# Sorted experts: six places for result rows and return addresses instead of three, VectorE's routing steps behind the products, the last sums shared with ScalarE

## The chip, the cores and the metric

The kernel runs on one core of a Trainium2 chip. The metric is the device time of one execution in microseconds (us), taken as the median over several runs. The core has five engines with instruction streams of their own: TensorE (PE, matrix products into PSUM banks), VectorE (DVE), ScalarE (ACT), GpSimd (POOL) and SyncE (SP). They meet only at semaphores. SP and POOL issue DMAs, which 16 DMA engines carry out; the ones that SP issues stand in queue q1, the indirect ones that POOL issues in queue q0.

## The reference, cut to what matters

The program is a decoder of two layers with six stages on `x` of shape (8, 256, 128), all in float32. The change lies in the third stage alone, a mixture of experts on 2048 tokens with 128 channels:

```python
def _swiglu(flat, gate_w, up_w, down_w):
    g = flat @ gate_w.T
    up = flat @ up_w.T
    return jax.nn.silu(g) * up @ down_w.T
out = _swiglu(flat, shared_gate, shared_up, shared_down)
probs = jax.nn.softmax(flat @ router_w.T, axis=-1)
top_vals, top_idx = jax.lax.top_k(probs, TOP_K)                 # TOP_K = 2
top_vals = top_vals / (top_vals.sum(-1, keepdims=True) + 1e-09)
combine = jnp.sum(jax.nn.one_hot(top_idx, E_ROUTED) * top_vals[..., None], axis=1)
for e in range(E_ROUTED):                                       # 7 experts, hidden width 512
    routed = routed + combine[:, e:e + 1] * _swiglu(flat, routed_gate[e], routed_up[e], routed_down[e])
return (out + routed).reshape(orig_shape)
```

The stage reads the layer norm of `x_res`, and its output is added to `x_res`.

## The kernel before, in words

`experts_stage` sorts the 4096 pairs of token and expert by expert, so that each expert sees only its own tokens. It goes in four steps.

*Routing.* TensorE turns the normed tokens (`xn_t`) and forms the router's logits. VectorE finds the two best experts per token (L1478 to L1495), TensorE counts with two products (L1632, L1634), and VectorE works out for each pair a place in a sorted list (`place_i`, L1500 to L1515), then the expert of each group of 256 places (`w_row`, L1517 to L1521, semaphore `owners_ready`) and the two shares of each token (`share`, L1524 to L1534). All of these stand in VectorE's stream ahead of its products for the shared expert.

*Scatter and shared expert.* POOL scatters the tokens with their return addresses into `x_sorted` in HBM by 32 indirect DMAs (L1416), two for each of 16 tiles. After the tiles 7 and 11 and after the last tile it issues one of the first three weight fetches (`fetch_weights`, L1410), 786 KB each: gate, up and down matrices of one expert. Meanwhile TensorE computes the shared expert in 16 pieces of gate and up products (`gate_up`, L1613) and four of down products (L1622). ScalarE takes the silu of each piece (L1449), VectorE multiplies (`hidden`, L1547) and adds the result to `x_res` (`add_shared`, L1538). TensorE's third piece waits for VectorE's product of the first.

*Routed slots.* SP waits for all scatters and then loads the groups in order (`rows`, L1387), each as soon as the place for it is free. There are `GROUPS` = 22 slots. TensorE handles them in this order: turn the rows of slot i+2 (`turn_rows`, L1648), gate and up products of slot i+1 (`slot_gate_up`, L1659, 16 recorded matmuls), down products of slot i (`slot_down_y`, L1669, 16 recorded matmuls). ScalarE takes two silus per slot (L1462) and copies the result into `y_rows` (`copy_y`, L1454). VectorE does two products per slot (`slot_hidden`, L1567) and then `take_rows(i + 2)`: it copies the turned rows out of PSUM (`rows_t`, L1556) and converts the return addresses into `back` (L1559). POOL, per slot i, first fetches the weights of slot i+3 once slot i's down products are done, then waits for `row_ready` and `y_copied`, and sends the 256 result rows home to `y_pairs` in HBM by two indirect DMAs (L1428), which read `y_rows` and `back`.

*Rings.* `rows`, `rows_t`, `w_routed`, `y_rows` and `back` all have `RING` = 3 places. So `take_rows(i)` on VectorE and `copy_y(i)` on ScalarE wait for the stores of slot i-3 to land (`y_stored`), and the weights of slot i+3 wait for slot i.

*Last sums.* SP waits for all stores and loads `y_pairs` back in four quarters of two halves (L1395). VectorE adds each half times its share to `x_res` with 32 fused multiply-adds (L1578). Then the next stage, channel attention, begins with a barrier.

The order within each engine is the order in which the code is written; there is no scheduler.

## Time and profile before

| what | value |
|---|---|
| median of 3 runs | 2002.53 us (2002.44 to 2002.82) |
| profiled execution | 1999.36 us, its span 1997.6 us |
| PE busy | 1706.2 us, 85% of the span |
| DVE busy | 1403.3 us, 70% |
| ACT busy | 1268.1 us, 63% |
| POOL busy | 1100.2 us, 55% |
| experts stage | about 1335 to 1574 us in the span |

The median is the number that a change is measured by. The busy shares are averages over six stages with different limits, so the stage in question is read by itself: its waits, its timeline, and the time that its DMAs take from issue to landing. In a timeline row the first number is the start in us from the span's start, the second the length; a row may merge several instructions (x16), and the brackets at its end hold the engine's idle time before it and what ended it.

### The profile page before, as it was taken

How to read it: one execution, taken by the hardware profiler on the slowest of the kernel's cores; microseconds unless marked ns; L12 is line 12 of the kernel's file. 1: busy time of each engine (PE TensorE's matmuls, PEld its weight loads, DVE VectorE, ACT ScalarE, POOL GpSimd, SP SyncE). 2: the span in 40 equal slices, each digit the busy share in tenths (PEclk: the TensorE clock that was granted, in tenths of full speed). 3: DMA queues.
4: the chain of work that ended last, by engine and by line, in shares of the span. 5: the costliest groups of instructions: out<-in, count | busy, mean ns of one | idle time of the engine just before them, and what ended most of it. 6: DMA issues, size and time to landing. Idle time of an engine off the chain costs nothing. (4 is left out here: it accounts for less than half of the span.)

```text
span 1997.6 us, 34811 instructions
## 1 busy us (share of the span) xinstructions
PE 1706.2 (85%) x9248; PEld 1279.8 (64%) x9248; DVE 1403.3 (70%) x2540; ACT 1268.1 (63%) x3944; POOL 1100.2 (55%) x1108
## 2 busy tenths in 40 slices
PE   5699999989999996899999999988888399997824
PEld 2465565555556554688888888854777278886623
DVE  6899989999999997366666666624222566665377
ACT  4689989989998995377777777622222245555223
POOL 1289979988998995065555556615344243131014
PEclk9599999999999998999999999988999699999965
DMA  1123323332332233100000001021444200001000
GB/s 40 48 97 102 101 87 102 101 97 97 100 104 90 100 104 123 47 4 8 9 8 8 7 5 37 2 73 65 130 152 160 58 1 1 0 0 47 0 18 21
DMA packets 65604, 117.81 MB, mean 59 GB/s; under 512 B 9315, under 2 KB 25835, under 8 KB 65115
## 3 DMA queue, kind: packets, MB, share of 16 engines
q1 hardware_dynamic: 59896, 94.24, 14.8%
q0 software_dynamic: 5600, 22.30, 3.3%
q8 instruction: 46, 0.75, 0.2%
q14 instruction: 62, 0.51, 0.1%
HBM read 108.27 MB, written 11.15 MB: 60 GB/s over the span
## 5 line engine op out<-in xcount | busy, mean ns | idle before, releaser
L288 POOL TENSOR_TENSOR m_work<-m_du,m_b_rows 128x1024 f32<-128x1024 f32 x256 | 605.1, 2364 | 142.8 <-DVE m_work L511 69.6
L511 DVE TENSOR_TENSOR_SCAN m_work<-m_banks,m_work 128x1024 f32<-128x1024 f32 x256 | 583.1, 2278 | 3.2 <-ACT m_banks L374 2.8
L374 ACT ACTIVATE m_banks<-m_delta,m_a_neg 128x510 f32<-128x510 f32 x512 | 332.6, 683 | 33.1 <-DVE m_work L511 2.8
L616 PE MATMUL m_banks<-m_ident,m_work 128*128 128x128 f32 x2048 | 276.4, 279 | 70.7 <-DVE m_y_last L502 51.0
L616 PEld LDWEIGHTS m_banks<-m_ident,m_work 128*128 128x128 f32 x2048 | 224.5, 143 | 159.8 <-DVE m_work L511 112.1
L963 ACT ACTIVATE c_e_b<-c_banks,c_nmax 128x77 f32<-128x77 f32 (+2 forms) x768 | 242.9, 341 | 74.1 <-DVE c_nmax L1066 73.2
L625 PE MATMUL m_banks<-m_hc,m_ident 128*128 128x512 f32 x512 | 263.3, 596 | 0.4
L875 POOL TENSOR_TENSOR c_e_b<-c_e_b,c_z_inv 128x154 f32<-128x154 f32 (+2 forms) x384 | 169.5, 470 | 161.7 <-DVE c_z_inv L1075 159.6
L388 ACT ACTIVATE m_hc<-m_banks,m_c_cols 128x256 f32<-128x256 f32 x512 | 213.0, 468 | 1.3 <-PE m_banks L616 1.1
L1780 ACT ACTIVATE h_e_b<-h_banks,h_nmax 128x256 f32<-128x256 f32 x256 | 118.9, 469 | 106.2 <-PE h_banks L1854 98.8
L626 PEld LDWEIGHTS m_banks<-m_hc,m_ident 128*128 128x128 f32 x512 | 97.6, 191 | 122.9 <-issue 122.9
L963 ACT ACTIVATION_READ_ACCUMULATOR c_e_b<-c_banks,c_nmax 128x1 f32 x768 | 164.9, 215 | 0.0
L1066 DVE TENSOR_REDUCE c_nmax<-c_banks 128x2 f32<-128x154 f32 (+2 forms) x384 | 104.7, 329 | 71.4 <-PE c_banks L1234 65.4
L626 PE MATMUL m_banks<-m_hc,m_ident 128*128 128x256 f32 x512 | 152.5, 380 | 0.0
L1854 PE MATMUL h_banks<-h_e_b,h_q_heads 128*128 128x256 f32 x512 | 134.5, 385 | 5.2 <-DVE h_q_heads L1809 5.0
L1261 PE MATMUL c_banks<-c_at_b,c_v_b 128*128 128x256 f32 x512 | 133.0, 382 | 1.2 <-DVE c_at_b L1089 0.6
L1823 DVE TENSOR_REDUCE h_nmax<-h_banks 128x2 f32<-128x512 f32 x128 | 88.4, 691 | 63.9 <-PE h_banks L1864 63.9
L1864 PE MATMUL h_banks<-h_v_heads,h_k_b 128*128 128x256 f32 x512 | 131.4, 379 | 1.7 <-ACT h_e_b L1780 1.1
L384 ACT ACTIVATE m_hc<-m_banks,m_c_cols 128x256 f32<-128x256 f32 x256 | 118.7, 464 | 21.2 <-PE m_banks L616 20.8
L502 DVE SCALAR_TENSOR_TENSOR m_y_last<-m_banks,m_c_cols,m_y_last 128x256 f32<-128x256 f32 x252 | 115.7, 459 | 10.0 <-ACT m_hc L384 9.8
L1854 PEld LDWEIGHTS h_banks<-h_e_b,h_q_heads 128*128 128x128 f32 x512 | 94.8, 190 | 25.8 <-DVE h_q_heads L1809 14.1
L1864 PEld LDWEIGHTS h_banks<-h_v_heads,h_k_b 128*128 128x128 f32 x512 | 97.0, 190 | 15.7 <-ACT h_e_b L1780 1.5
(392 smaller groups left out, 2927.2 us busy)
## 6 DMA issues: line engine op xcount, KB each, us to landing
m_b_rows<-m_b_scratch SPq DMA_DIRECT2D x256, 256.0 KB, 3.1
c_weights<-in_c_weights SPq DMA_DIRECT2D x1, 3072.0 KB, 12.3
e_x_sorted<-in_e_fill SPq DMA_DIRECT2D x1, 2838.0 KB
e_rows<-e_x_sorted SPq DMA_DIRECT2D x22, 129.0 KB, 2.2
e_y_back<-e_y_pairs SPq DMA_DIRECT2D x8, 256.0 KB, 4.1
c_weights<-in_c_band SPq DMA_DIRECT2D x1, 1771.0 KB
c_v_b<-c_v_ap_scratch SPq DMA_DIRECT2D x8, 140.0 KB
x_res<-in_x SPq DMA_DIRECT2D x1, 1024.0 KB, 5.4
```

The costliest lines, as they stand in the source:

```text
L288: nc.gpsimd.tensor_tensor(bx[slot % 2].rearrange("p (k n) -> p k n", k=CT), du[:, :, cols], over_k(b_rows[:, slot, :]), ALU.mult).then_inc ...
L374: ins = nc.scalar.activation(time(decay[slot % 2])[:, 2 * k:2 * k + 2, 1:], time(delta[:, k, cols])[:, :, 1:], ACT.Exp, scale=a_neg[:, k, ...
L388: ins = nc.scalar.activation(hc[:, slot, i * DI:(i + 1) * DI], turned_block(i), ACT.Identity, scale=c_col(quarter, i, j))
L511: nc.vector.tensor_tensor_scan(state[slot], decay[slot], bx[slot], 0.0, ALU.mult, ALU.add)\
L616: ins = nc.tensor.transpose(turned_block(i)[:, k * P:(k + 1) * P], state[slot % 2][:, k * QUARTER + i * P:k * QUARTER + (i + 1) * P], iden ...
L625: nc.tensor.matmul(banks[:, y_bank, :], ident[:], hc[:, slot, 0:2 * DI], start=start, stop=stop)
L626: nc.tensor.matmul(banks[:, y_bank + 1, 0:DI], ident[:], hc[:, slot, 2 * DI:3 * DI], start=start, stop=stop)\
L875: ins = nc.gpsimd.tensor_tensor(e_b[:, n % DEEP, :, k0:k1], e_b[:, n % DEEP, :, k0:k1], bcast(z_inv[:, n % DEEP, :, seg], k1 - k0), ALU.mult)
L963: ins = nc.scalar.activation(e_b[:, n % DEEP, a, k0:k1], s_bank[n % 2][:, a, k0:k1], ACT.Exp, bias=nmax[:, n % DEEP, a, seg:seg + 1], accu ...
L1261: ins = nc.tensor.matmul(o_bank[pair % 2][:, m % 2, :], v[:, kt, pair * P:(pair + 1) * P], at_b[:, m % 2, kt, :], start=(kt == 0), stop=(k ...
L1854: ins = nc.tensor.matmul(y_bank[slot], q_heads[:, a, m, :], e_b[:, m % 2, a, :], start=(m == 0 and a == 0), stop=(m == H - 1 and a == 1))
L1864: ins = nc.tensor.matmul(s_bank[n % 2][:, a, :], k_b[:, slot, a, :], v_heads[:, slot, n, :], start=True, stop=True)
```

## The change

Results and return addresses (`y_rows`, `back`, and the semaphores `y_stored`) get `Y_RING` = 6 places; rows, turned rows and weights keep three. On POOL the second weight fetch moves from behind tile 11 to behind the last tile. On VectorE the four steps that find the experts of the groups move behind the first two products of the shared expert, and the steps for the shares behind the last product of the routed slots; two multiplications of the shares become one. In the last sums, ScalarE multiplies the second half of each quarter by its share in place, and VectorE adds it with one wide addition per quarter. The rest of the moved code is the same, and left out here.

```diff
--- before.py
+++ after.py
@@ -1316,7 +1316,7 @@
     GROUPS = (2 * TOK + (E - 1) * (GROUP - 1)) // GROUP
     SLOTS = GROUPS * GROUP
     ROW = D + 1
-    RING = 3
+    RING, Y_RING = 3, 6
     PAD_ROUND = 1.5 * 2.0 ** 23 * GROUP
 
     with ExitStack() as ctx:
@@ -1350,10 +1350,10 @@
         silu = sb("silu", [P, 2, BANK])
         hidden = sb("hidden", [P, 2, FT, BANK])
         rows = sb("rows", [P, RING, 2, ROW])
-        back = [sb(f"back{i}", [P, 2], mybir.dt.uint32) for i in range(RING)]
+        back = [sb(f"back{i}", [P, 2], mybir.dt.uint32) for i in range(Y_RING)]
         rows_t = sb("rows_t", [P, RING, GROUP])
         slot_hidden = sb("slot_hidden", [P, 2, FT, GROUP])
-        y_rows = sb("y_rows", [P, RING, 2, D])
+        y_rows = sb("y_rows", [P, Y_RING, 2, D])
         y_back = sb("y_back", [P, 2, TILES, D])
         banks = ctx.enter_context(nc.psum_tensor("e_banks", [P, 8, BANK], F32))
 
@@ -1365,8 +1365,9 @@
         shared_loaded = sem("shared_loaded")
         gu_done, silu_done, h_done, down_done, y_added = (sem(n) for n in (
             "gu_done", "silu_done", "h_done", "down_done", "y_added"))
-        w_loaded, row_loaded, y_stored = ([sem(f"{n}{i}") for i in range(RING)] for n in (
-            "w_loaded", "row_loaded", "y_stored"))
+        w_loaded, row_loaded = ([sem(f"{n}{i}") for i in range(RING)] for n in ("w_loaded", "row_loaded"))
+        y_stored = [sem(f"y_stored{i}") for i in range(Y_RING)]
+        share_ready, y_weighed = sem("share_ready"), sem("y_weighed")
         row_turned, row_ready, slot_gu, slot_silu, slot_h, slot_down, y_copied = (sem(n) for n in (
             "row_turned", "row_ready", "slot_gu", "slot_silu", "slot_h", "slot_down", "y_copied"))
         y_loaded = [sem(f"y_loaded{q}") for q in range(4)]
@@ -1387,8 +1388,8 @@
                 sp.dma_start(rows[:, i % RING, :, :],
                              x_sorted[i * GROUP:(i + 1) * GROUP, :].rearrange("(h p) r -> p h r", p=P))\
                     .then_inc(row_loaded[i % RING], 16)
-            for i in range(RING):
-                sp.wait_ge(y_stored[i], 32 * len(range(i, GROUPS, RING)))
+            for i in range(Y_RING):
+                sp.wait_ge(y_stored[i], 32 * len(range(i, GROUPS, Y_RING)))
             for q in range(4):
                 for j in range(2):
                     start = j * TOK + q * BANK
@@ -1416,8 +1417,9 @@
                     nc.gpsimd.indirect_dma_start(
                         x_sorted[:, :], bass.IndirectOffsetOnAxis(ap=place_i[j][:, t:t + 1], axis=0),
                         xn[j][:, t, :], None).then_inc(scattered, 16)
-                if t in (7, 11):
-                    fetch_weights((t - 7) // 4)
+                if t == 7:
+                    fetch_weights(0)
+            fetch_weights(1)
             fetch_weights(2)
             for i in range(GROUPS):
                 if i + RING < GROUPS:
@@ -1426,8 +1428,8 @@
                 pool.wait_ge(y_copied, i + 1)
                 for h in range(2):
                     nc.gpsimd.indirect_dma_start(
-                        y_pairs[:, :], bass.IndirectOffsetOnAxis(ap=back[i % RING][:, h:h + 1], axis=0),
-                        y_rows[:, i % RING, h, :], None).then_inc(y_stored[i % RING], 16)
+                        y_pairs[:, :], bass.IndirectOffsetOnAxis(ap=back[i % Y_RING][:, h:h + 1], axis=0),
+                        y_rows[:, i % Y_RING, h, :], None).then_inc(y_stored[i % Y_RING], 16)
 
         @block.scalar
         def _(act):
@@ -1450,8 +1452,8 @@
 
             def copy_y(i):
                 act.wait_ge(slot_down, i + 1)
-                after(act, y_stored[i % RING], 32 * (i // RING))
-                nc.scalar.activation(y_rows[:, i % RING, :, :].rearrange("p h d -> p (h d)"),
+                after(act, y_stored[i % Y_RING], 32 * (i // Y_RING))
+                nc.scalar.activation(y_rows[:, i % Y_RING, :, :].rearrange("p h d -> p (h d)"),
                                      banks[:, 6 + i % 2, 0:2 * D], ACT.Copy).then_inc(y_copied, 1)
 
             act.wait_ge(h_done, CH * FT)
@@ -1463,6 +1465,13 @@
                 if i > 0:
                     copy_y(i - 1)
             copy_y(GROUPS - 1)
+
+            act.wait_ge(share_ready, 1)
+            for q in range(4):
+                act.wait_ge(y_loaded[q], 32)
+                for t in range(4 * q, 4 * q + 4):
+                    ins = nc.scalar.activation(y_back[:, 1, t, :], y_back[:, 1, t, :], ACT.Identity, scale=share[:, 1, t:t + 1])
+                ins.then_inc(y_weighed, 1)
 
         @block.vector
         def _(dve):
@@ -1514,11 +1523,50 @@
                 chain.link(nc.vector.tensor_reduce(place_f[:, j, :], hit[:], AX_X, ALU.add))
                 nc.vector.tensor_copy(place_i[j][:], place_f[:, j, :]).then_inc(placed, 1)
 
-            chain.link(nc.vector.tensor_tensor(before[:], starts[:],
-                                               ends[:, 1:E].unsqueeze(1).to_broadcast([P, GROUPS, E - 1]), ALU.is_ge))
-            chain.link(nc.vector.tensor_reduce(owner[:], before[:], AX_X, ALU.add))
-            chain.link(nc.vector.tensor_scalar(owner[:], owner[:], E - 2.0, float(P), ALU.min, ALU.mult))
-            nc.vector.tensor_scalar(w_row[:], owner[:], lane[:, 0:1], None, ALU.add).then_inc(owners_ready, 1)
+            def find_owners():
+                chain.link(nc.vector.tensor_tensor(before[:], starts[:],
+                                                   ends[:, 1:E].unsqueeze(1).to_broadcast([P, GROUPS, E - 1]), ALU.is_ge))
+                chain.link(nc.vector.tensor_reduce(owner[:], before[:], AX_X, ALU.add))
+                chain.link(nc.vector.tensor_scalar(owner[:], owner[:], E - 2.0, float(P), ALU.min, ALU.mult))
+                nc.vector.tensor_scalar(w_row[:], owner[:], lane[:, 0:1], None, ALU.add).then_inc(owners_ready, 1)
+
...
+            for c in range(CH):
+                for f in range(FT):
+                    n = c * FT + f
+                    dve.wait_ge(silu_done, n + 1)
+                    after(dve, down_done, c - 1)
+                    nc.vector.tensor_tensor(hidden[:, c % 2, f, :], silu[:, f % 2, :], banks[:, 2 + f % 2, :],
+                                            ALU.mult).then_inc(h_done, 1)
+                    if n == 1:
+                        find_owners()
+                if c > 0:
+                    add_shared(c - 1)
+            add_shared(CH - 1)
...
+            def take_rows(i):
+                dve.wait_ge(row_turned, i + 1)
+                after(dve, slot_gu, 2 * (i - RING + 1))
+                nc.vector.tensor_copy(rows_t[:, i % RING, :], banks[:, 4 + i % 2, 0:GROUP])
+                dve.wait_ge(row_loaded[i % RING], 16 * (i // RING + 1))
+                after(dve, y_stored[i % Y_RING], 32 * (i // Y_RING))
+                nc.vector.tensor_copy(back[i % Y_RING][:], rows[:, i % RING, :, D]).then_inc(row_ready, 1)
...
+                if i + 2 < GROUPS:
+                    take_rows(i + 2)
             dve.wait_ge(exp_done, 1)
             chain.link(nc.vector.tensor_reduce(total[:], expo[:], AX_X, ALU.add))
...
             chain.link(nc.vector.reciprocal(total[:], total[:]))
-            for j in range(2):
-                chain.link(nc.vector.tensor_tensor(share[:, j, :], share[:, j, :], total[:], ALU.mult))
...
+            nc.vector.tensor_tensor(share[:], share[:], total[:].unsqueeze(1).to_broadcast([P, 2, TILES]), ALU.mult)\
+                .then_inc(share_ready, 1)
+
+            dve.wait_ge(share_ready, 1)
             for q in range(4):
+                r = slice(4 * q, 4 * q + 4)
                 dve.wait_ge(y_loaded[q], 32)
-                for j in range(2):
-                    for t in range(4 * q, 4 * q + 4):
-                        if j == 1 and t == 4 * q:
-                            chain.link(ins)
-                        ins = nc.vector.scalar_tensor_tensor(
-                            out=x_res[:, t, :], in0=y_back[:, j, t, :], scalar=share[:, j, t:t + 1], in1=x_res[:, t, :],
-                            op0=ALU.mult, op1=ALU.add)
+                for t in range(4 * q, 4 * q + 4):
+                    ins = nc.vector.scalar_tensor_tensor(
+                        out=x_res[:, t, :], in0=y_back[:, 0, t, :], scalar=share[:, 0, t:t + 1], in1=x_res[:, t, :],
+                        op0=ALU.mult, op1=ALU.add)
+                chain.link(ins)
+                dve.wait_ge(y_weighed, q + 1)
+                nc.vector.tensor_tensor(x_res[:, r, :], x_res[:, r, :], y_back[:, 1, r, :], ALU.add)
 
         @block.tensor
         def _(pe):
```

VectorE, between the place of the second half of the pairs and the shared expert's products, before (`e_before`, `e_owner`, `e_w_row` are the steps for the experts of the groups, `e_total` and `e_share` those for the shares):

```order
L1515 CAST e_place_i<-e_place_f 128x16
L1517 TENSOR_TENSOR e_before<-e_starts,e_ends 128x154
L1519 TENSOR_REDUCE e_owner<-e_before 128x22
L1520 TENSOR_SCALAR e_owner<-e_owner 128x22
L1521 TENSOR_SCALAR e_w_row<-e_owner,e_lane 128x22
L1524 TENSOR_REDUCE e_total<-e_expo 128x16
L1525 RECIPROCAL e_total<-e_total 128x16
```

and at the same place after:

```order
L1524 CAST e_place_i<-e_place_f 128x16
L1544 TENSOR_TENSOR e_hidden<-e_silu,e_banks 128x512 x2
L1527 TENSOR_TENSOR e_before<-e_starts,e_ends 128x154
L1529 TENSOR_REDUCE e_owner<-e_before 128x22
L1530 TENSOR_SCALAR e_owner<-e_owner 128x22
L1531 TENSOR_SCALAR e_w_row<-e_owner,e_lane 128x22
L1544 TENSOR_TENSOR e_hidden<-e_silu,e_banks 128x512 x6
```

Two products (`e_hidden`) now stand ahead of the four steps, and the steps for the shares are gone from here.

POOL, from the scatters to the first result stores, before:

```order
L1416 DMA e_x_sorted<-e_xn,e_place_i 5632x129 x16
L1410 DMA e_w_routed<-in_e_routed,e_w_row 128x1536
L1416 DMA e_x_sorted<-e_xn,e_place_i 5632x129 x8
L1410 DMA e_w_routed<-in_e_routed,e_w_row 128x1536
L1416 DMA e_x_sorted<-e_xn,e_place_i 5632x129 x8
L1410 DMA e_w_routed<-in_e_routed,e_w_row 128x1536 x2
L1428 DMA e_y_pairs<-e_y_rows,e_back 9728x128 x2
```

and after:

```order
L1417 DMA e_x_sorted<-e_xn,e_place_i 5632x129 x16
L1411 DMA e_w_routed<-in_e_routed,e_w_row 128x1536
L1417 DMA e_x_sorted<-e_xn,e_place_i 5632x129 x16
L1411 DMA e_w_routed<-in_e_routed,e_w_row 128x1536 x3
L1430 DMA e_y_pairs<-e_y_rows,e_back 9728x128 x2
```

The second fetch has moved behind the last eight scatters; the third of the row `x3` is slot 3's and waits for slot 0, as before.

VectorE, at the end of the stage, after (before, the 32 fused multiply-adds L1578 stood there in one row):

```order
L1581 TENSOR_TENSOR e_share<-e_share,e_total 128x32
L1589 SCALAR_TENSOR_TENSOR x_res<-e_y_back,e_share,x_res 128x128 x4
L1594 TENSOR_TENSOR x_res<-x_res,e_y_back 128x512
L1589 SCALAR_TENSOR_TENSOR x_res<-e_y_back,e_share,x_res 128x128 x4
L1594 TENSOR_TENSOR x_res<-x_res,e_y_back 128x512
```

Half of the multiply-adds have become one wide addition per quarter.

## Rows read from the trace of the kernel before

**Rows 1.** Waits, routed slots, 1412 to 1566 us: waiter, cause, us, times, longest.

```profile
DVE e_back L1559 <- DMA e_y_pairs<-e_y_rows,e_back: 91.8, 19, 5.5
PE e_banks L1659 <- DVE e_slot_hidden L1567: 16.4, 17, 1.6
```

**Rows 2.** Timeline of all engines, slots 2 and 3: start, length, engine, line.

```profile
1430.13 0.17 DVE L1559 CAST e_back<-e_rows 128x2 uint32<-128x2 f32 x1 [5.41 <-DMA e_y_pairs<-e_y_rows,e_back]
...
1431.07 3.69 PE L1659 MATMUL e_banks<-e_rows_t,e_w_routed 128*128 128x256 f32 x16 [1.35 <-DVE e_slot_hidden L1567]
...
1436.58 0.38 ACT L1454 ACTIVATE e_y_rows<-e_banks 128x256 f32<-128x256 f32 x1 [1.19 <-PE e_banks L1669]
```

**Rows 3.** Timeline of ACT, the copies of slot 0 and slot 20.

```profile
1424.07 0.38 ACT L1454 ACTIVATE e_y_rows<-e_banks 128x256 f32<-128x256 f32 x1 [1.19 <-PE e_banks L1669]
...
1553.96 0.38 ACT L1454 ACTIVATE e_y_rows<-e_banks 128x256 f32<-128x256 f32 x1 [1.19 <-PE e_banks L1669]
```

**Rows 4.** Timeline of PE, two slots without a stall.

```profile
1418.63 3.62 PE L1659 MATMUL e_banks<-e_rows_t,e_w_routed 128*128 128x256 f32 x16
...
1424.09 3.62 PE L1659 MATMUL e_banks<-e_rows_t,e_w_routed 128*128 128x256 f32 x16
```

**Rows 5.** Timeline of POOL, slot 3's weight fetch; tile `e_w_routed`, its 22 fetches.

```profile
1424.84 0.96 POOL L1410 DMA_INDIRECT e_w_routed<-in_e_routed,e_w_row  x1 [17.41 <-ACT e_y_rows L1454]
...
DMA to landing us min/median/max: 4.8/5.2/6.0
```

**Rows 6.** Timelines of POOL, SP and PE, last scatter to first turned rows.

```profile
1405.20 0.96 POOL L1416 DMA_INDIRECT e_x_sorted<-e_xn,e_place_i  x1 [0.30 <-issue]
...
1407.55 29.19 SPq L1387 DMA_DIRECT2D e_rows<-e_x_sorted  x8
...
1412.16 0.76 PE L1648 MATMUL e_banks<-e_ident,e_rows 128*128 128x128 f32 x4 [3.45 <-DMA e_rows<-e_x_sorted]
```

**Rows 7.** Row loads; DMA queues in 1408.2 to 1410.5 and 1410.5 to 1412.5.

```profile
DMA to landing us min/median/max: 2.0/2.2/4.5
...
DMA packets 114, 0.70 MB, mean 305 GB/s; under 512 B 0, under 2 KB 0, under 8 KB 114
...
q0 software_dynamic: 114, 0.70, 93.5%
...
q1 hardware_dynamic: 816, 0.40, 68.5%
```

**Rows 8.** Stretches: us, PE, PEld, DVE, ACT, POOL busy, PEclk, DMA share, GB/s.

```profile
1371.00:1373.00 2.00, 2.00 (x4) 0.96 (x3) 0.69 (x1) 0.60 (x1) 1.67 (x2) 0.52 0.20 66
...
1414.00:1416.00 2.00, 2.00 (x6) 1.62 (x5) 0.00 (x0) 0.00 (x0) 0.00 (x0) 0.50 0.50 132
1416.00:1418.00 2.00, 2.00 (x8) 1.59 (x7) 0.69 (x1) 0.60 (x1) 0.00 (x0) 0.68 0.00 0
```

**Rows 9.** Timelines of DVE and PE, routing steps and shared expert.

```profile
1362.21 0.31 DVE L1517 TENSOR_TENSOR e_before<-e_starts,e_ends 128x154 f32<-128x154 f32 x1
...
1363.32 0.27 DVE L1524 TENSOR_REDUCE e_total<-e_expo 128x16 f32<-128x128 f32 x1
...
1366.66 1.29 DVE L1547 TENSOR_TENSOR e_hidden<-e_silu,e_banks 128x512 f32<-128x512 f32 x2
...
1367.40 13.29 PE L1613 MATMUL e_banks<-e_xn_t,e_w_shared 128*128 128x512 f32 x24 [9.43 <-DVE e_hidden L1547]
...
1401.41 7.31 PE L1622 MATMUL e_banks<-e_w_shared,e_hidden 128*128 128x128 f32 x64
```

**Rows 10.** Timeline of DVE, last sums and a wide addition; tile `e_y_back`, its loads.

```profile
1565.07 8.99 DVE L1578 SCALAR_TENSOR_TENSOR x_res<-e_y_back,e_share,x_res 128x128 f32<-128x128 f32 x32 [11.58 <-DMA e_y_back<-e_y_pairs]
...
1384.30 0.69 DVE L1538 TENSOR_TENSOR x_res<-e_banks,x_res 128x512 f32<-128x512 f32 x1 [2.26 <-PE e_banks L1622]
...
L1395 SPq DMA_DIRECT2D e_y_back<-e_y_pairs x8: 360/507/860, 1561.1 to 1565.2; - x8
...
DMA to landing us min/median/max: 3.1/4.1/5.3
```

More of the change, by code:

```diff
@@ L1515, in _ @@
                 nc.vector.tensor_copy(place_i[j][:], place_f[:, j, :]).then_inc(placed, 1)
-            chain.link(nc.vector.tensor_tensor(before[:], starts[:],
-                                               ends[:, 1:E].unsqueeze(1).to_broadcast([P, GROUPS, E - 1]), ALU.is_ge))
-            chain.link(nc.vector.tensor_reduce(owner[:], before[:], AX_X, ALU.add))
-            chain.link(nc.vector.tensor_scalar(owner[:], owner[:], E - 2.0, float(P), ALU.min, ALU.mult))
-            nc.vector.tensor_scalar(w_row[:], owner[:], lane[:, 0:1], None, ALU.add).then_inc(owners_ready, 1)
-            dve.wait_ge(exp_done, 1)
-            chain.link(nc.vector.tensor_reduce(total[:], expo[:], AX_X, ALU.add))
-            chain.link(nc.vector.reciprocal(total[:], total[:]))
-            chain.link(nc.vector.tensor_tensor(expo[:], expo[:], bcast(total[:], E), ALU.mult))
-            for j in range(2):
-                chain.link(nc.vector.tensor_tensor(hit[:], expo[:], best[j][:], ALU.mult))
-                chain.link(nc.vector.tensor_reduce(share[:, j, :], hit[:], AX_X, ALU.add))
-            chain.link(nc.vector.tensor_tensor(total[:], share[:, 0, :], share[:, 1, :], ALU.add))
-            chain.link(nc.vector.tensor_scalar(total[:], total[:], 1e-9, None, ALU.add))
-            chain.link(nc.vector.reciprocal(total[:], total[:]))
-            for j in range(2):
-                chain.link(nc.vector.tensor_tensor(share[:, j, :], share[:, j, :], total[:], ALU.mult))
+            def find_owners():
[4 more added lines that the diff above has]
+                nc.vector.tensor_scalar(w_row[:], owner[:], lane[:, 0:1], None, ALU.add).then_inc(owners_ready, 1)
             def add_shared(c):
@@ L1557, in take_rows @@
                 dve.wait_ge(row_loaded[i % RING], 16 * (i // RING + 1))
-                after(dve, y_stored[i % RING], 32 * (i // RING))
-                nc.vector.tensor_copy(back[i % RING][:], rows[:, i % RING, :, D]).then_inc(row_ready, 1)
+                after(dve, y_stored[i % Y_RING], 32 * (i // Y_RING))
+                nc.vector.tensor_copy(back[i % Y_RING][:], rows[:, i % RING, :, D]).then_inc(row_ready, 1)
             take_rows(0)
@@ L1570, in _ @@
                     take_rows(i + 2)
+            dve.wait_ge(exp_done, 1)
+            chain.link(nc.vector.tensor_reduce(total[:], expo[:], AX_X, ALU.add))
+            chain.link(nc.vector.reciprocal(total[:], total[:]))
+            chain.link(nc.vector.tensor_tensor(expo[:], expo[:], bcast(total[:], E), ALU.mult))
+            for j in range(2):
+                chain.link(nc.vector.tensor_tensor(hit[:], expo[:], best[j][:], ALU.mult))
+                chain.link(nc.vector.tensor_reduce(share[:, j, :], hit[:], AX_X, ALU.add))
+            chain.link(nc.vector.tensor_tensor(total[:], share[:, 0, :], share[:, 1, :], ALU.add))
+            chain.link(nc.vector.tensor_scalar(total[:], total[:], 1e-9, None, ALU.add))
+            chain.link(nc.vector.reciprocal(total[:], total[:]))
+            nc.vector.tensor_tensor(share[:], share[:], total[:].unsqueeze(1).to_broadcast([P, 2, TILES]), ALU.mult)\
+                .then_inc(share_ready, 1)
+            dve.wait_ge(share_ready, 1)
             for q in range(4):
+                r = slice(4 * q, 4 * q + 4)
                 dve.wait_ge(y_loaded[q], 32)
-                for j in range(2):
-                    for t in range(4 * q, 4 * q + 4):
-                        if j == 1 and t == 4 * q:
-                            chain.link(ins)
-                        ins = nc.vector.scalar_tensor_tensor(
-                            out=x_res[:, t, :], in0=y_back[:, j, t, :], scalar=share[:, j, t:t + 1], in1=x_res[:, t, :],
-                            op0=ALU.mult, op1=ALU.add)
+                for t in range(4 * q, 4 * q + 4):
[5 more added lines that the diff above has]
+                nc.vector.tensor_tensor(x_res[:, r, :], x_res[:, r, :], y_back[:, 1, r, :], ALU.add)
         @block.tensor
```

## The prediction, made before the changed kernel ran

> **What bounds the kernel now.** The edit touches one stage of six, the experts, which runs from 1335 to 1574 us of a span of 1997.6. I read the waits of its routed part first, then the timeline of all engines there, then the DMA landings. Of 131 us of routed slots (22 groups of 256 places), VectorE spends 91.8 us waiting in 19 pieces for `y_pairs` stores to land before it copies return addresses into `back`; the tensor engine's own waits behind it are 16.4 us for the slot products alone [rows 1]. The timeline shows the mechanism. With three places, `take_rows(3)` needs the store of slot 0. VectorE runs in order, so the two products of slot 2 (L1567), whose silu was ready, stand behind that copy: the cast runs at 1430.13, the next gate and up matmuls start at 1431.07, and the copy of slot 2's result starts at 1436.58 [rows 2].
>
> Take T(i) as the start of the ScalarE copy of slot i's result (L1454). T(0) is 1424.07 and T(20) is 1553.96: 129.9 us for 20 slots, 6.49 each [rows 3]. Without a stall the tensor engine goes from one slot's gate matmuls to the next's in 5.46 us (1418.63 to 1424.09) [rows 4]. So 20.7 us of the 129.9 are stall, which is all that the routed part could give.
>
> The recurrence goes over two slots. T(0) to the cast of slot 3 is 6.06 us, cast to matmuls 0.94, matmuls to T(2) 5.51: 12.51 [rows 2, 3].
>
> **Six places for results and addresses.** The wait of `take_rows(i)` and of `copy_y(i)` is now on the store of slot i-6, landed some three slots (16 us) before; it costs nothing, and nothing queues behind it. What is late next? The weight ring keeps three places. Slot i+3's weights are issued by POOL after slot i's last matmul, 0.77 us after T(i) (1424.84 against 1424.07), and land 4.8 to 6.0 us after their issue, median 5.2 [rows 3, 5]. The gate matmuls of slot i+3 need them. The unstalled engine would want them at T(i)+5.5 (two slots of 5.46 less the 5.4 us from the start of a slot's gate matmuls to its T). They come at 0.77+5.2 = 6.0 at the median. So the weights become the bound. I take 5.3 us for the landing, a little over the median: the faster pace puts 12% more bytes per us on the same DMA engines, and of two interleaved chains the later one counts at each step. A pair of slots is then 0.77 + 5.3 + 0.1 (landing to first matmul, an estimate: the first row load lands 4.5 after 1407.55 and its matmul starts at 1412.16 [rows 6, 7]) + 5.51 = 11.7 us. Ten pairs are 117.0 us against 129.9: **-12.9 us**. Bounds from the rows: all landings at 4.8 give 11.2 and 112 (-17.9); all at 6.0 give 12.4 and 124 (-5.9).
>
> POOL has per slot one fetch and two stores at about 1.28 us each (three issues, 3.8 us), under 5.46, so it stays ahead. Row loads have two slots of slack. The last two slots and their stores run as before, since POOL's four store issues after T(20) set their end.
>
> **The second weight fetch behind the scatters.** POOL issued 32 scatters and three fetches at 1.27 us each; the last scatter starts at 1405.20 with fetch 2 right behind it, and SP, which waits for all scatters, issues the row loads at 1407.55, whose first matmul is at 1412.16 [rows 6]. With fetch 1 moved behind, the last scatter and SP's loads are 1.27 us earlier (1406.28). But those loads pass into a stretch with two weight fetches instead of one. Before, the row loads took 4.5 us where 2.2 is the median, because until 1410.5 the software queue q0 held 93.5% of the engines and q1 moved only afterwards [rows 7]. One end: rows get in after fetch 1, whose packets end 1.27 us sooner than fetch 2's did: -1.3 us. Other end: the two loads that the tensor engine needs first are through only after both fetches; at 305 GB/s [rows 7] a fetch of 786 KB takes 2.6 us, fetches are issued 1.27 apart, so the pair ends 1.3 us later than one did, and the start is +1.2. I take **+1.2**, because in rows 7 q1 stood still for as long as q0 had a fetch under way.
>
> The Trainium skill (DMA: Bandwidth & Descriptors, Queues, rings and completion order) says that an engine round-robins between queues and drains a whole packet from one before it switches. By that rule the first row load slips in between the two fetches and the second follows the second fetch; as the tensor engine turns both before its first gate matmuls, the sum is the same +1.2. The trace so far has one queue change only and agrees with either reading.
>
> The tensor engine also waits longer, and its clock answers. Before, after 3.4 us of idleness it ran at 0.50 of the clock (1.2 GHz) in 1414 to 1416 and at 0.68 in the next 2 us, 3.4 us low in all, 1.7 lost. After the 9.4 us of idleness before 1367.40 it was low until about 1373, 5.5 us, 2.75 lost [rows 8, 9]. Now it idles some 8 to 9 us. So between +0.3 and +1.0; I take **+0.6**. Start together: **+1.8** (from -1.0 to +2.2).
>
> **Routing steps moved behind the products.** VectorE's four owner steps (1362.21 to 1363.4) and eleven or so share steps (1363.32 to 1366.6) stood ahead of the first two products, at 1366.66, and the tensor engine waited for them until 1367.40 [rows 9]. Now the products start at about 1362.3, 4.4 us sooner, and the shared matmuls, whose last piece ended at 1408.7 (1401.41 + 7.31) [rows 9], end near 1404.3. That is worth **0**: routed work cannot start before the scatters and row loads (1412.16 before), and this only widens the idleness counted above. The owners are ready near 1364.9, the first fetch issues some 19 us later: covered. The shares (3.3 us) go into VectorE's idle time after its last slot product, 1553.5 to 1565.07: covered by over 8 us. Were that cover gone, they would cost 3.3.
>
> **Last sums.** Before, 32 fused multiply-adds took 8.99 us from 1565.07, 0.281 each [rows 10]. Now VectorE does 16 (4.5 us) and four additions of 128x512. An addition of 128x512 with one operand in PSUM took 0.69 [rows 10]; with both in SBUF I take 0.65. With 0.15 for two waits, a quarter is 1.12+0.15+0.65 = 1.92 and four are 7.7. ScalarE's copy of twice the columns took 0.38 [rows 2], so its four scalings of a quarter are at most 1.5 us beside VectorE's 1.12 and can hold it up to 0.4 in the first quarter alone. The loads issue until 1565.2 and land 3.1 to 5.3 later [rows 10], by 1570.5 at worst, and the last quarter needs its own at 1571. So **-1.1** (from -0.4 to -1.4). Waiting on six store semaphores instead of three costs SP under 0.1.
>
> **Sum.** -12.9 + 1.8 - 1.1 = -12.2 us. The profiled execution took 1999.36 us with a span of 1997.6; it would become 1987.2. The median of the runs is 2002.53, 3.2 above the profiled one; the same difference gives **1990.3 us**.
>
> **Rivals.** *The tensor engine sets the pace:* weights land before they are wanted. Landing would have to be 4.7 us or less; the least of 22 is 4.8 and the median 5.2, which speaks against it [rows 5]. For it: with the return wait gone the row loads move away from the fetches' neighbourhood in some slots. 20 slots at 5.46 are 109.2, -20.7, and in sum -20.0: 1982.5 us. Chance 0.12.
>
> The Trainium skill (DMA: Bandwidth & Descriptors, Anatomy of one DMA) puts a DMA from POOL's queue at about 2.0 us plus the bytes over 436 GB/s, an estimate of 3.8 us for 786 KB, which would bring about this rival. The trace's 5.2 disagrees.
>
> *Weights land later than before:* the faster pace and the row loads lengthen each fetch to the longest seen, 6.0. -5.9+0.7 = -5.2: 1997.3 us. Chance 0.10.
>
> *Slower than before:* each fetch is held behind row packets as the first row load was behind a fetch (4.5 for 2.2, +2.3 us) [rows 7]. Landing 7.5, a pair 13.9, ten 139: +9.1+0.7 = +9.8: 2012.3 us. It decides from a landing of 6.5, where ten pairs cost what the gain left. A row load is 129 KB against 786, which speaks against it. Chance 0.03.
>
> *The wait only moves:* another wait in VectorE's row copy, such as the row loads' ring, keeps the period at 6.49. Then -1.1+1.8: 2003.2 us. Against it: the three row loads in flight are issued a slot or two early. Chance 0.03.
>
> **How the numbers follow.** Forecast 0.72, rivals 0.12, 0.10, 0.03, 0.03. The forecast's own range, by landings of 5.0 to 5.6 (-16 to -10 for the slots) and the bounds of the other terms, is 1985.5 to 1994.5. To hold 8 in 10 I go to 1983.5, towards the first rival, and to 1995.5, towards the second. A difference of 0.2% (4.0 us) is about what a measurement of this kernel can tell from no change. Faster by more: the forecast, the first rival and most of the second, 0.91; within: the rest of the second and the last, 0.06; slower 0.03.
>
> **What would show it.** Right: VectorE's wait for `y_pairs` at the cast of `back` is gone; T(20)-T(0) is near 117; gate matmuls wait for the landing of `w_routed` about 0.6 us per slot; row loads are issued near 1406.3 but their first matmul is no earlier than 1412; the last sums end near 7.9 us after they start. Wrong: T(20)-T(0) of 109 to 111 (first rival), over 121 (second), a VectorE wait for anything but PE and ScalarE inside a slot (last), or any change outside this stage above a microsecond, which I have put at nothing.

## The result, and the profile after

| | before | after | forecast |
|---|---|---|---|
| median | 2002.5 us (2002.44 to 2002.82, 4 runs) | 1989.91 us (1987.62 to 1991.74, 4 runs) | 1990.3 us |
| profiled execution | 1999.36 | 1988.91 | 1987.2 |

The ratio is 0.9944, 95% interval 0.9931 to 0.9958. The time lies in the range and close to the point. The total is not much of a test: in three other sets of runs the kernel before took 1993.11 to 2008.54 us, with medians of 1999.73 to 2002.53. So the two traces are set side by side, in stretches of the profiled executions (the "place" is the end of VectorE's second cast of `place_i`; T(i) as in the prediction):

| stretch, us | before | after | change | forecast |
|---|---|---|---|---|
| start to place | 1362.30 | 1361.93 | -0.37 | 0 |
| place to T(0) | 61.77 | 61.71 | -0.06 | +1.8 |
| T(0) to T(20) | 129.89 | 121.09 | -8.80 | -12.9 |
| T(20) to the end of the last sums | 20.10 | 19.62 | -0.48 | -1.1 |
| the rest | 423.53 | 422.78 | -0.75 | 0 |

That is -10.5 against -12.2. The median fell by 12.6 because the profiled run of before lay 3.1 under its median and that of after only 1.0. The terms are the test, and the largest is off by 4.1 us. The copies of slots 0 and 20 (against [rows 3]):

```profile
1423.64 0.38 ACT L1456 ACTIVATE e_y_rows<-e_banks 128x256 f32<-128x256 f32 x1 [1.19 <-PE e_banks L1683]
...
1544.73 0.38 ACT L1456 ACTIVATE e_y_rows<-e_banks 128x256 f32<-128x256 f32 x1 [1.19 <-PE e_banks L1683]
```

The waits in the routed slots, 1412 to 1551 us (waiter, cause, us in total, times, longest), against [rows 1]:

```profile
DVE e_slot_hidden L1566 <- ACT e_silu L1464: 77.9, 44, 3.6
...
PEld e_banks L1673 <- DVE e_back L1558: 9.4, 8, 1.6
PE e_banks L1673 <- DVE e_back L1558: 8.8, 10, 1.4
```

The 91.8 us on `y_pairs` are gone. TensorE still waits at its gate matmuls. The row names VectorE's cast, but the timeline has that cast at 1429.66 for 0.16 us and the matmuls at 1430.06: a gate matmul waits for two semaphores, and the later one is the landing of its weights. These are slot 3's: POOL issued their fetch at 1424.38, and it landed 5.59 us later, at 1429.97. In 13 of the 19 slots from slot 3 on the gate matmuls start 0.09 us after such a landing.

```profile
1424.38 0.94 POOL L1411 DMA_INDIRECT e_w_routed<-in_e_routed,e_w_row  x1 [17.36 <-ACT e_y_rows L1456]
...
1429.66 0.16 DVE L1558 CAST e_back<-e_rows 128x2 uint32<-128x2 f32 x1
1429.84 6.84 SPq L1388 DMA_DIRECT2D e_rows<-e_x_sorted  x2
1429.88 0.98 POOL L1411 DMA_INDIRECT e_w_routed<-in_e_routed,e_w_row  x1 [1.97 <-ACT e_y_rows L1456]
...
1430.06 3.69 PE L1673 MATMUL e_banks<-e_rows_t,e_w_routed 128*128 128x256 f32 x16 [0.78 <-DVE e_back L1558]
```

SP's row load (1429.84) now stands 0.04 us ahead of POOL's next weight fetch (1429.88, slot 4's). The tile `e_w_routed`, against [rows 5]:

```profile
DMA to landing us min/median/max: 5.1/5.6/7.1
```

### The profile page after: what moved, and what is told of

It reads as the page before. It is cut to its first block and busy times, and to the rows that moved or that the text cites. A ratio compares the mean times of both kernels' runs of the same rounds, so it can differ in the third digit from the quotient of the medians.

```text
span 1987.1 us, 34815 instructions
## 1 busy us (share of the span) xinstructions
PE 1702.3 (86%) x9248; PEld 1279.1 (64%) x9248; DVE 1405.1 (71%) x2527; ACT 1273.1 (64%) x3960; POOL 1099.7 (55%) x1108
## 5 line engine op out<-in xcount | busy, mean ns | idle before, releaser
L502 DVE SCALAR_TENSOR_TENSOR m_y_last<-m_banks,m_c_cols,m_y_last 128x256 f32<-128x256 f32 x252 | 115.2, 457 | 10.5 <-ACT m_hc L384 10.3
```

## The experiments

All kernels compute the whole output. Times of one run only are given as such; where the total can't decide, the stretches of the table above do. "Landing" is the mean time from issue to landing over the weight fetches of slots 3 to 21.

| kernel | place to first gate matmul | place to T(0) | T(0) to T(20) | landing | median, us |
|---|---|---|---|---|---|
| before | 50.9 | 61.8 | 129.9 | 5.25 | 2002.5 |
| after | 50.5 | 61.7 | 121.1 | 5.67 | 1989.9 |
| ring only | 50.6 | 59.8 | 120.6 | 5.61 | 1987.7 |
| rest only | 51.6 | 62.5 | 135.4 | 5.27 | 2000.9 |
| four weight places | 53.0 | 64.7 | 108.9 | 5.68 | 1981.8 |
| row loads ahead of fetches | 51.4 | 62.7 | 115.9 | 5.17 | 1989.5 |
| row loads behind fetches | 52.9 | 64.6 | 116.1 | 5.25 | 1983.5 (1 run) |
| rows first | 47.6 | 58.9 | 122.8 | 5.64 | 1984.7 |
| fetch at old place | 51.2 | 62.3 | 120.7 | 5.62 | 1990.3 (1 run) |
| routing at old place | 52.3 | 62.6 | 121.6 | 5.64 | 1992.8 (1 run) |
| old sums | 52.0 | 62.5 | 119.6 | 5.54 | 1993.3 (1 run) |
| all of the last gains | 47.7 | 58.8 | 108.9 | 5.33 | 1975.5 |
| the same, routing at old place | 48.0 | 57.8 | 108.9 | 5.33 | 1974.8 |

### Which part brings the gain

The ring alone, as an edit of the kernel before:

```diff
-    RING = 3
+    RING, Y_RING = 3, 6
```

with `back`, `y_rows` and `y_stored` in `Y_RING` places. 

> The kernel before with the six places for results and return addresses alone; routing steps, fetch order and last sums as before. Theory A (the weights' landing sets the routed pace once the return wait is gone, and this is nearly all of the change's gain): the first slot's copy to slot 20's shrinks from 129.9 us to about 121, as in the changed kernel, VectorE's wait for the stores is gone, and the time is 9 us below before (ratio 0.9955). Rival B (the other parts carry a good share of the gain, by an earlier and better filled start): the slots give 9 but the start comes 1 to 2 us later than in the changed kernel and the end 1 us later, so the changed kernel's further gain of 3 us is theirs.

Measured: 120.6 us for 20 slots; ratio to before 0.9953 [0.9924, 0.9982].

Everything but the ring, as an edit of the changed kernel:

```diff
-    RING, Y_RING = 3, 6
+    RING, Y_RING = 3, 3
```

> The changed kernel with results and return addresses put back to three places; routing steps, fetch order and last sums stay changed. Theory A: slot 0's copy to slot 20's is back at 130 us, VectorE waits some 90 us for stores again, and the time is 1 to 2 us below before (ratio 0.9992). Rival B: 3 us or more below before (0.9985 or less).

Measured: 0.9992 [0.9975, 1.0009], and the old wait is back (waits, 1405 to 1545 us):

```profile
DVE e_back L1558 <- DMA e_y_pairs<-e_y_rows,e_back: 86.2, 18, 7.0
```

The 135.4 us hold one wait of 7.0 us for a store, after which TensorE had idled 3.03 us and its clock was low until 1461.8; that slot took 11.7 us, and apart from it the slots ran as before. The gain in the slots is the ring's alone. The totals show no gain of the other parts either: the interval without the ring includes 1, and the ring alone (1987.7) is not slower than the whole change (1989.9).

### What the slots wait for now

A fourth place for the weights alone (`W_RING` also stands for `RING` wherever `w_routed` and `w_loaded` are indexed):

```diff
+    W_RING = 4
-                after(pool, slot_down, i - RING + 1)
+                after(pool, slot_down, i - W_RING + 1)
             fetch_weights(2)
+            fetch_weights(3)
```

> The changed kernel with four places for the weights; the fourth is fetched behind the third at the start, and slot i+4's weights follow slot i. Theory A (the landing of the weights is what holds TensorE in the slots): the waits before the gate matmuls go, 20 slots take 20 x 5.46 = 109.2 us in place of 121.1, and the time falls by 11 to 12 us under the changed kernel's (about 1978). Rival (it is the DMA engines' throughput, not the lead of the fetch, that sets the pace): the landing moves out by as much as the lead grows, 20 slots stay near 119 to 121, and the time stays near 1989. Rival of the start: a third fetch beside the row loads delays the first gate matmuls by another 1 to 2 us.

Measured: 108.9 us for 20 slots, 5.46 each, 0.9898 [0.9869, 0.9928]. TensorE's timeline, 1430 to 1438 us, shows two slots without a gap, 5.45 us apart, though a fetch lands hardly sooner than in the changed kernel (5.68 in the mean, 5.50 without slot 3's, which took 9.0; there 5.67):

```profile
1431.52 3.62 PE L1675 MATMUL e_banks<-e_rows_t,e_w_routed 128*128 128x256 f32 x16
...
1436.97 1.25 PE L1675 MATMUL e_banks<-e_rows_t,e_w_routed 128*128 128x256 f32 x5
```

So the landing of the weights was the bound, as forecast, and VectorE's cast was not. T(0) came 64.7 us after the place; whether the third fetch beside the row loads did that is not shown, since one kernel with the changed start and two such fetches had 64.6.

Why do they land in 5.67 us and not in 5.3? In the changed kernel the 16 fetches with a row load issued within 0.04 us of them took 5.72 us in the mean, the last three, which have none, 5.38. The row load's packets go first (DMA queues, 1430.8 to 1431.6 us: packets, MB, share of the 16 engines):

```profile
q1 hardware_dynamic: 267, 0.13, 66.4%
q0 software_dynamic: 1, 0.01, 1.9%
```

To move row loads and fetches apart without changing what is loaded, SP waits for one more thing, the last matmul of slot i-5. It ends almost a slot after the row load went out so far, but 0.7 us ahead of the next fetch:

```diff
                 after(sp, row_ready, i - RING + 1)
+                after(sp, slot_down, i - 4)
```

> The changed kernel with one more wait on SP: the load of group i also waits for slot i-5's last matmul, so that each row load starts some 0.7 us earlier against the next weight fetch (it comes three slots ahead of its use). In the changed kernel the row load's packets end where the fetch's begin, and the fetch lands 5.7 us after its issue on average, against 5.25 before. Theory C (the neighbouring row load lengthens the fetch): the landing falls back to 5.2 to 5.3, 20 slots take about 117, and the time is 4 us under the changed kernel's (about 1986). Theory D (the whole traffic in shorter slots lengthens it): landing and time do not move by more than 0.1 and 1 us.

Measured: the row load is issued at T+0.04, its fetch 0.74 us later:

```profile
1444.55 0.38 ACT L1457 ACTIVATE e_y_rows<-e_banks 128x256 f32<-128x256 f32 x1 [1.19 <-PE e_banks L1684]
1444.59 0.36 SPq L1389 DMA_DIRECT2D e_rows<-e_x_sorted  x1
...
1445.33 0.98 POOL L1412 DMA_INDIRECT e_w_routed<-in_e_routed,e_w_row  x1 [1.93 <-ACT e_y_rows L1457]
```

and the fetches land in (tile `e_w_routed`):

```profile
DMA to landing us min/median/max: 4.8/5.2/7.6
```

The landing fell to 5.17 and 20 slots to 115.9; ten pairs of 0.77 + 5.17 + 0.1 + 5.51 are 115.5. That shows the cause in the trace, and the other kernels bear it out: in all traces together, from slot 4 on, 122 fetches with a row load less than 0.1 us ahead took 5.64 us in the mean, and 68 with one 0.5 to 1.6 us ahead 5.19. In the total it is not shown: 1989.52 (1982.84 to 1992.57, 5 runs). This profiled run had its place 3.0 us and T(0) 4.0 us later, but why four of the five runs came out no faster is open.

The other side: the row load in the middle of a fetch.

```diff
+                after(sp, slot_silu, 2 * i - 9)
```

> The changed kernel with one more wait on SP: the load of group i also waits for the first silu of slot i-5, which puts its packets into the middle of a weight fetch. Theory C (a row load beside a fetch lengthens it): the fetches land 5.9 us or more after their issue on average, against 5.67 in the changed kernel and 5.17 with the row loads set apart, and 20 slots take 124 us or more, with a step of two slots longer by what the landing is. Theory D (only the sum of the traffic counts): the landing stays within 0.1 of 5.67 and 20 slots near 121.

This edit did nothing: the wait was always over, and row loads stayed 0.03 us ahead of the fetches. The run repeats the changed kernel: 120.05 us, landing 5.59, one run of 1987.98. With the right count:

```diff
+                after(sp, slot_silu, 2 * i - 7)
```

> The changed kernel with SP's load of group i also waiting for the first silu of slot i-4, which comes about 2.6 us after slot i-6's copy and puts the packets into the middle of a weight fetch (the wait tried before this, for slot i-5's silu, was always over, so that kernel was a repeat of the changed one). Theory C (a row load beside a fetch lengthens it): the fetches land 5.8 us or more after their issue on average, against 5.6 to 5.7 in the changed kernel and 5.17 with the row loads set apart, and 20 slots take 123 us or more. Theory D (only the sum of the traffic counts): within 0.1 of 5.6 and near 121.

Measured: row loads issued 2.2 us behind the fetch lengthened it not at all, 5.26 us, and 20 slots took 116.1. The row loads waited instead (queues in 1435.0 to 1437.2, then in 1437.3 to 1438.9; then the tile `e_rows`):

```profile
q0 software_dynamic: 112, 0.69, 98.0%
...
q0 software_dynamic: 89, 0.20, 32.5%
q1 hardware_dynamic: 272, 0.13, 28.6%
```

```profile
DMA to landing us min/median/max: 2.1/3.7/8.0
```

My expectation that sharing as such costs the fetch time fell. What is left: a row load whose packets stand just ahead of the fetch's delays it by some 0.4 us (0.3 to 0.5, by which fetches one compares); one behind it pays itself (3.7 us for 2.2), and that wait is hidden.

### The start

The changed start was traced six times in this form (after, rest only, row loads ahead, row loads behind, the no-op, old sums): place to first gate matmul 50.5 to 52.9, mean 51.8, place to T(0) 61.7 to 64.6, mean 62.8. The old start was traced twice: 50.7 and 60.8 (59.8, 61.8) in the mean. The means differ by 2.0 us, but the two old starts lie 1.9 apart and one of them (61.8) as high as the lowest changed one, so a cost is likely and its size not shown; the trace of after had the changed start at its cheapest. There, TensorE turned the first rows at 1410.54 and the second not before 1411.90, when their load had landed (the first row of the three is the end of the shared products):

```profile
1395.30 7.31 PE L1636 MATMUL e_banks<-e_w_shared,e_hidden 128*128 128x128 f32 x64
1410.54 0.66 PE L1662 MATMUL e_banks<-e_ident,e_rows 128*128 128x128 f32 x2 [7.94 <-DMA e_rows<-e_x_sorted]
1411.90 0.69 PE L1662 MATMUL e_banks<-e_ident,e_rows 128*128 128x128 f32 x2 [0.70 <-DMA e_rows<-e_x_sorted]
```

The stretch 1414 to 1416 (columns as in [rows 8]):

```profile
1414.00:1416.00 2.00, 2.00 (x6) 1.55 (x6) 0.00 (x0) 0.00 (x0) 0.00 (x0) 0.50 0.26 66
```

After 7.94 us of idleness the granted clock is 0.50, 1.2 GHz. What the clock costs is seen between the two old starts: from first gate matmul to T(0) the ring-only kernel took 9.2 us with the clock up (3.15 us idle before), the kernel before 10.9 with it low until 1417.3 (3.45 us idle, [rows 6, 8]).

The second fetch back at its old place, all else as changed:

```diff
-                if t == 7:
-                    fetch_weights(0)
-            fetch_weights(1)
+                if t in (7, 11):
+                    fetch_weights((t - 7) // 4)
```

> The changed kernel with fetch 1 back behind tile 11; all else as changed. Theory A (two fetches beside the row loads cost as much as the earlier last scatter brings): the last scatter is 1.3 us later, both row loads land 4.2 to 4.5 us after their issue, and slot 0's copy comes 61.5 to 62 us after the last place, as in the changed kernel. Rival (the move of the fetch is a gain): it comes 1 us or more later.

Measured: the first two row loads land alike (4.55 and 4.54 us), but T(0) comes 62.3 us after the place, as with the fetch behind the scatters. Moving the fetch is worth nothing.

Both fetches held until the two row loads have landed:

```diff
+            pool.wait_ge(row_loaded[1], 16)
             fetch_weights(1)
             fetch_weights(2)
```

> The changed kernel with the fetches 1 and 2 held on POOL until the first two row loads have landed. Theory A: the two row loads land 2.2 to 2.6 us after their issue, not 4.6 and 5.6; the first gate matmuls start 3 us earlier after the last place (47 to 48 us, against 50.4), the clock is low for less of them, slot 0's copy comes 59 us after the last place, and the time is 2 to 3 us under the changed kernel's. Rival: the row loads' time is their own start-up after the scatters, stays above 4 us, and the time does not move or gets worse by the late fetches.

Measured: the row loads land in 2.3 us, T(0) comes 58.9 us after the place, 3.9 under the mean of the changed starts and 2.8 under the lowest; 0.9916 [0.9893, 0.9939]. The 20 slots took 122.8 in this trace. The held fetches are not the reason, since the first four slots ran as in the changed kernel; two late landings, 7.2 and 7.0 us, are.

The routing steps back ahead of the products, all else as changed (the steps for the shares likewise):

```diff
-                    if n == 1:
-                        find_owners()
...
+            find_owners()
             def add_shared(c):
```

> The changed kernel with VectorE's owner and share steps put back ahead of the products; fetch 1 stays behind the scatters. Theory A: the first gate matmuls start as late as in the changed kernel (50.4 to 52.4 us after the last place in its three executions so far), since the row loads set that, but TensorE idles 3 to 5 us before them, not 8, and the time from them to slot 0's copy falls from 11.2 to between 9.2 and 10.9. Rival: they start 1 us or more later than that, since VectorE's steps push out something else that the slots need.

Measured: TensorE idles 2.55 and 2.75 us instead of 7.94 and 0.70, yet T(0) comes at 62.6: the second row load, 7.4 us on its way in that run, set it. The idle time was only moved.

Then all that had helped, together: four weight places, the earlier row loads, and rows first.

```diff
+            pool.wait_ge(row_loaded[1], 16)
             fetch_weights(1)
             fetch_weights(2)
+            fetch_weights(3)
```

> The changed kernel with four places for the weights, the fetches 1, 2 and 3 held on POOL until the first two row loads have landed, and the row loads set apart from the fetches by the wait for slot i-5's last matmul. Theory A (the slots are bound by the weights' landing, the start by the row loads that share the DMA engines with the fetches): 20 slots take 109.2 us, and slot 0's copy comes about 59 us after the last place is written, against 61.7 in the changed kernel and 64.7 with four places alone, so the time is 3 to 5 us under that of four places alone, about 1977. Rival (the fetches, issued later, now hold slots 1 and 2): slot 0's copy stays at 61 us or later, or the second and third slot take over 7 us, and nothing is gained on four places alone.

Measured: 1975.48 us (1974.03 to 1978.68), 0.9879 [0.9855, 0.9903]; T(0) at 58.8, 20 slots in 108.9.

And the same with the routing steps back ahead of the products, by the edit above: 

> The kernel with four places for the weights, fetches behind the first row loads and row loads set apart, with VectorE's owner and share steps put back ahead of the products. Theory A (routing steps behind the products only let TensorE finish the shared expert sooner, wait longer for the rows, and start the slots at the low clock): the shared products end 4 us later, TensorE idles 1 us or less before the rows in place of 5, its clock stays at 1.00, and slot 0's copy comes 57 to 58 us after the last place, against 58.8 with the steps behind; time 1 us under that or the same (1974 to 1976). Rival (the earlier shared expert is a gain that the row loads hid): with the row loads now early, the shared expert is late next and the slots start 1 us or more later, 60 us after the last place.

Measured: 1974.8 us (1974.16 to 1979.5), 0.9884 [0.9865, 0.9903]. Here the shared products end just before the rows come, and the clock stays up. With the steps behind (PE timeline, then the stretch 1408 to 1410):

```profile
1406.92 1.08 PE L1666 MATMUL e_banks<-e_ident,e_rows 128*128 128x128 f32 x4 [5.77 <-DMA e_rows<-e_x_sorted]
```

```profile
1408.00:1410.00 2.00, 1.83 (x5) 1.51 (x5) 0.54 (x4) 0.00 (x0) 1.47 (x2) 0.50 0.24 38
```

With the steps ahead:

```profile
1408.00 0.66 PE L1666 MATMUL e_banks<-e_ident,e_rows 128*128 128x128 f32 x4 [0.79 <-DVE x_res L1554]
```

```profile
1408.00:1410.00 2.00, 1.56 (x8) 1.25 (x9) 0.90 (x4) 0.00 (x0) 1.62 (x2) 1.00 0.22 37
```

T(0) comes 57.8 us after the place, 1.0 sooner, though the steps that were to be hidden stand on VectorE's path again. The totals don't tell the two apart.

### The last sums

The old 32 fused multiply-adds, all else as changed:

```diff
-                chain.link(ins)
-                dve.wait_ge(y_weighed, q + 1)
-                nc.vector.tensor_tensor(x_res[:, r, :], x_res[:, r, :], y_back[:, 1, r, :], ALU.add)
```

with `for j in range(2)` around the multiply-adds again, and without ScalarE's scalings. 

> The changed kernel with the last sums as before, 32 fused multiply-adds on VectorE alone. Theory A: the sums take 9.0 to 9.3 us from their start, against 8.0 to 8.3, and slot 20's copy to the end of the sums 20.1 to 20.6, against 19.1 to 19.8. Rival (the loads of the last quarters, not VectorE, end the sums): no difference over 0.3 us.

Measured, VectorE's timeline:

```profile
1554.73 8.99 DVE L1585 SCALAR_TENSOR_TENSOR x_res<-e_y_back,e_share,x_res 128x128 f32<-128x128 f32 x32 [8.85 <-DMA e_y_back<-e_y_pairs]
```

8.99 us and 20.5 from T(20) to their end, where the other kernels with shared sums have 7.5 to 8.5 and 19.0 to 20.0 (means 8.0 and 19.5). The changed kernel's own:

```profile
1556.08 1.14 DVE L1589 SCALAR_TENSOR_TENSOR x_res<-e_y_back,e_share,x_res 128x128 f32<-128x128 f32 x4 [8.68 <-DMA e_y_back<-e_y_pairs]
1557.43 0.69 DVE L1594 TENSOR_TENSOR x_res<-x_res,e_y_back 128x512 f32<-128x512 f32 x1 [0.22 <-ACT e_y_back L1473]
1558.69 1.14 DVE L1589 SCALAR_TENSOR_TENSOR x_res<-e_y_back,e_share,x_res 128x128 f32<-128x128 f32 x4 [0.57 <-DMA e_y_back<-e_y_pairs]
...
1563.66 0.69 DVE L1594 TENSOR_TENSOR x_res<-x_res,e_y_back 128x512 f32<-128x512 f32 x1
```

## Why the prediction was right, point by point

**The bound after the change: right.** VectorE's wait for `y_pairs` is gone, the landing of weights sets the pace, and a fourth place for them takes the stall away (108.9 us; the first rival's 109.2, but only with another edit). A pair is 0.77 + 5.67 + 0.1 + 5.51 = 12.05, ten are 120.5, and 121.1 were measured: the recurrence holds. Its sign of "about 0.6 us per slot" did not follow from it, though: 117 us less 109.2 are 0.4 per slot. That 0.6 were measured (121.1 less 109.2) is the same miss as in the next point.

**The landing: the step that failed in size.** The gain of the slots, -8.8, lies outside the -16 to -10 that the forecast gave them, and 121.09 is over the 121 that it named as the sign of its second rival. "Row loads have two slots of slack" was true of the rows themselves and costed at nothing for the fetches. Before, with VectorE held up at every cast, row loads came at changing distances from the fetches: eight of the 19 fetches had theirs 0.5 to 1.5 us ahead and took 5.14 us in the mean. Once the cast follows the turned rows at once, SP issues the row load 0.74 us after T in every slot, and POOL its fetch at 0.77. Each of 16 fetches has a row load within 0.04 us. That turned 5.3 into 5.67 and -12.9 into -8.8; with the row loads set 0.7 us ahead the slots take 115.9, which is 5.2 us less. The prediction's own reason for 5.3 in place of 5.2, more bytes per us, is not borne out: with row loads apart and slots of 5.46 us (the two combined kernels) the fetches from slot 4 on land in 5.2 us. The first rival said that row loads would move away from the fetches; they moved to them. The second rival's mechanism (row loads lengthen fetches) was thus at work at half its size.

**The start: +1.8, not visible in the one trace (-0.1), in the means of repeats +2.0, and not shown.** One sign failed: the first matmul on the rows came at 1410.54 and not at 1412 or later; it was the second rows' that came at 1411.90. The first row load landed after 4.5 to 5.1 us, the second after 5.6 to 8.0 in the kernels with two fetches behind the scatters, as the Trainium skill's rule (DMA: Bandwidth & Descriptors, Queues, rings and completion order) has it; the even 4.5 of both with the fetch at its old place agrees as well. But the sum's split is not confirmed: undoing the fetch's move alone, or the routing's alone, left T(0) at 62.3 and 62.6. How any cost divides between the clock and the second row load stays open: equal kernels scatter by 2.9 us here, the old start by 1.9.

**The routing steps at 0: right,** and more plainly than forecast: the shared products end earlier (1402.6 against 1408.7 in [rows 9]) and TensorE waits longer.

**The last sums: -1.1, right.** The undone edit gives +1.0 against the mean of the others; the traces with the old sums (before, ring only, old sums) have 20.1 to 20.6 us from T(20) to the end, the eleven with shared sums 19.0 to 20.0. In the trace of after they took 8.28 and not 7.7, of which 0.57 is the second quarter's wait for its load, and each wide addition is 0.69 and not 0.65.

**Other stages at nothing: right in size.** The rest differs by -0.75 between the profiled runs, and by up to 5 us (422.8 to 427.8) among kernels that are equal there.

**The total** agrees better than its terms, and that is luck: 4.1 us too much gain in the slots was offset by the start, 1.9 below its forecast in this trace, and by 2.1 us from where the profiled runs lay to their medians.

## What to carry to other kernels

After a ring has been deepened the next shorter ring can bound, as the weights' did here: put down for each ring the time from "place free" to "data there" beside the time its places cover, and deepen those together (here a fourth place of 786 KB for the weights was worth another 12 us of slots). A removed stall also aligns what it had scattered: look at which transfers are now issued at the same instant. Work finished earlier ahead of a wait for DMA was worth nothing here and can cost the clock; let the transfers that the next stage needs first go alone.

## What the hardware showed that was not expected

- A small load (129 KB) on q1 just ahead of a fetch (786 KB) on q0 lengthens the fetch by some 0.4 us (5.64 in the mean of all traces); 0.7 us ahead or 2.2 us behind, by nothing (5.15 and 5.26, against a median of 5.23 for the fetches at the end, which have none).
- The same small load, issued behind a fetch, takes 3.7 us where it takes 2.2 alone, and the second one 5.6 to 8.0 beside two fetches.
- A fetch landed after 5.2 us with row loads apart; its first packets start 1.7 us behind the issue, and some 3.5 us of packets follow (slots 19 to 21 with row loads ahead, stores of results among them); the Trainium skill (DMA: Bandwidth & Descriptors, Anatomy of one DMA) would make it an estimate of 3.8.
- TensorE's clock, after 5.5 to 9.1 us of idleness, was granted at 0.50 until 2.4 to 5.1 us behind the first gate matmul; after 0.79 us of idleness it stayed at 1.00. Around 3 us both were seen: up after 3.15, low after 3.03, after 3.45, and after 2.55 and 2.75 with two short matmuls between.
